# A fused eight-layer kernel: how the third attention ends, and what of the two layers behind it is made there

**Profile.** The page is one execution under the profiler, slowest core; times in us unless marked ns, Lnnn a source line. Parts: engine busy times, 40 slices in busy tenths (PEclk is TensorE's granted clock), DMA queues, the critical chain, the costliest instruction groups (busy, mean ns, idle before and its releaser), DMA issues.

```text
span 558.8 us, 8749 instructions; the slowest of 8 cores (552.8 to 558.8 us)
## 1 busy us (share of the span) xinstructions
PE 445.9 (80%) x3205; PEld 301.1 (54%) x3205; DVE 359.5 (64%) x743; ACT 270.6 (48%) x557; POOL 234.8 (42%) x288
## 2 busy tenths in 40 slices
PE   1997999978679895688788848677689699957996
PEld 0553788855434433144444434333359589846895
DVE  3345686767779994689888944687422354046776
ACT  2674364445310432789888964355452445123441
POOL 3555266323230000377777850855653200033782
PEclk9999899999778898588988677798999859976999
DMA  7972000039320007599999992500440004000000
GB/s 223 308 230 88 1 1 1 1 100 323 108 75 1 0 0 226 119 175 160 163 179 179 164 161 99 203 0 1 177 143 1 0 2 162 9 0 1 1 1 19
DMA packets 74705, 53.17 MB, mean 95 GB/s; under 512 B 69829, under 2 KB 70901, under 8 KB 72616
## 3 DMA queue, kind: packets, MB, share of 16 engines
q1 hardware_dynamic: 74664, 52.63, 39.1%
HBM read 35.58 MB, written 0.26 MB: 64 GB/s over the span
## 4 chain that ended last, share of the span: by engine, by line
PE 52%; DVE 20%; POOL 9%; issue 8%; ACT 5%; DMA 4%; SPq 1%; POOLq 0%; DVEq 0%; ACTq 0%
PE ps L380 11%; POOL arena_b L1440 4%; PE ps L1873 4%; DVE arena_a L1482 4%; PE ps L2140 3%; PE ps L1116 3%; PE ps L2147 3%; PE ps L2109 3%; DMA arena_c<-arena_b 2%; PE ps L1249 2%; PE ps L668 2%; PE ps L329 2%; PE ps L1318 2%; POOL arena_c L150 2%; PE ps L1578 1%
## 5 line engine op out<-in xcount | busy, mean ns | idle before, releaser
L1482 DVE TENSOR_SCALAR_CACHE_REDUCE arena_a<-ps,arena_c 128x1024 bf16<-128x1024 f32 x64 | 84.0, 1313 | 11.6 <-PE ps L1578 5.3
L1538 ACT ACTIVATE arena_a<-ps,arena_c 128x1024 f32<-128x1024 f32 x64 | 76.5, 1196 | 4.8 <-DVE arena_a L1482 4.8
L1578 PE MATMUL ps<-arena_c 128*128 128x512 bf16 x128 | 46.8, 460 | 15.8 <-ACT arena_a L1538 14.4
L148 POOL TENSOR_SCALAR var_e<-bn_mv 128x2 f32<-128x2 f32 x8 | 1.5, 191 | 134.2 <-DVE bn_mv L160 134.2
L1873 PE MATMUL ps<-arena_b,ctxT 128*128 128x512 f32 x104 | 52.3, 639 | 2.7 <-DVE x_res L1500 1.5
L380 PE MATMUL ps<-arena_c_r 128*128 128x256 f32 x306 | 46.8, 312 | 0.9 <-DVE arena_c_r L560 0.9
L380 PEld LDWEIGHTS ps<-arena_c_r 128*128 128x128 f32 x306 | 42.8, 215 | 3.3 <-DVE arena_c_r L560 1.1
L1440 POOL TENSOR_SCALAR arena_b<-arena_a,arena_c 128x1024 f16<-128x1024 f32 x32 | 35.8, 1119 | 3.4 <-DMA arena_c<-arena_b 0.3
L1440 POOL TENSOR_SCALAR arena_b<-arena_a 128x1024 f16<-128x1024 f32 x32 | 33.4, 1045 | 2.5
L1873 PEld LDWEIGHTS ps<-arena_b,ctxT 128*128 128x128 f32 x104 | 20.2, 207 | 21.9 <-issue 19.3
L1578 PEld LDWEIGHTS ps<-arena_c 128*128 128x128 bf16 x128 | 9.2, 104 | 41.3 <-ACT arena_a L1538 34.0
(11 more groups left out here) (321 smaller groups left out, 1066.4 us busy)
## 6 DMA issues: line engine op xcount, KB each, us to landing
arena_a<-in_m_wa SPq DMA_DIRECT2D x1, 2176.0 KB, 8.5
arena_a<-in_m_wb SPq DMA_DIRECT2D x1, 2176.0 KB, 14.5
arena_b<-in_m_w SPq DMA_DIRECT2D x1, 2176.0 KB, 10.1
ctxT<-in_ctxT SPq DMA_DIRECT2D x1, 2048.0 KB, 11.9
arena_a<-in_m_wa SPq DMA_DIRECT2D x1, 2048.0 KB, 14.7
arena_a<-in_m_wb SPq DMA_DIRECT2D x1, 2048.0 KB, 20.6
arena_a<-in_m_w SPq DMA_DIRECT2D x1, 2048.0 KB, 29.8
arena_a<-in_ctx SPq DMA_DIRECT2D x1, 2048.0 KB, 9.7
```

Source lines behind the costliest of these rows:

```text
L1482: nc.vector.tensor_scalar(scaled, score(i, half), nsq[:, j, h:h + 1], start, ALU.mult, ALU.min, accum_out=bias[:, i % 2, half:half + 1]).t ...
L1538: nc.scalar.activation(part(n, half, ex), score(n, half), ACT.Exp, scale=sq[:, j, h:h + 1], bias=bias[:, n % 2, half:half + 1], accum_out= ...
L1578: m = nc.tensor.matmul(score(n, half)[:, b * BANK:(b + 1) * BANK], a2_qT[:, h, j * P:(j + 1) * P], a2_kT[:, h // 2, (2 * half + b) * BANK: ...
```

**Timings so far.**

| | us |
|---|---|
| median of 3 runs | 564.73 (563.07 to 564.89) |
| profiled execution, its own time | 560.62 |
| its span, the slowest of 8 cores (core 3) | 558.8 |
| spans of the 8 cores | 552.8 to 558.8 |

**Reference program.**

```python
# L2_xattn: 16 heads of 16, 2048 keys
q, k, v = fq_sym(q, -1), fq_sym(k, -1), fq_sym(v, 2)      # rounded to 127 steps
attn = softmax(q @ k.T)
attn = fq_unsigned(attn)                                  # rounded to 255 steps
x = x + (attn @ v) @ Wp + bp
# L2_ffn: 256 -> 1024 -> 256
def bit_linear(x, w, b):
    x_dq = round(x * 127 / max|x|) / (127 / max|x|)
    g = mean(|w|)                                         # the weight's "size"
    w_dq = clip(round(w / g), -1, 1) * g                  # ternary weights
    return x_dq @ w_dq.T + b
x = x + bit_linear(silu(bit_linear(y, gate)) * bit_linear(y, val), out)   # y = layernorm(x)
# L3_xattn: 16 query heads, 4 key and value heads of 128, on 2048 rows of context
q = rms_norm(layernorm(x) @ Wq); k = rms_norm(ctx @ Wk); v = ctx @ Wv
x = x + (softmax(q @ k.T / sqrt(128)) @ v) @ Wo
```

**Modification.**

- The weights of the last two units (30 and 31) aren't transposed by DMA but by TensorE, in four halves of eight 128 x 128 blocks into free PSUM banks; VectorE copies three of the halves to SBUF, ScalarE one.
- The fourth attention's first two blocks of keys are projected in the end of the third attention, each as two parts between the other matmuls. Block 0 goes there through all its steps up to the turning; block 1 has its sums made during the next layer norm.
- The sizes of the first two feed-forward weights and the first two passes on weight 0 are also made there.
- The last two blocks of values go from the feed-forward to the fourth attention, one behind its query projection, one behind the second group of scores.

Lines left out are marked; the helper that makes a weight ternary is the one of before, moved out of its function, and left-out loops of the feed-forward start at block 1 where they started at 0.

```diff
-        def ln_vector(vs, k):
+        def ln_vector(vs, k, meanwhile=None):
             statistics(vs, k)
+            if meanwhile:
+                meanwhile(vs)
             vs.eng.wait_ge(ln_rstd, k + 1)
...
             scaled = hi([HALF], BF16)
+            done_slot = carve(A, 6144 + (N - 3) % EXS * CT, 6144 + ((N - 3) % EXS + 1) * CT)
+            ao, aT, o = done_slot([T, D]), done_slot([KB, TOK]), done_slot([T, D])
             START = 3.0e38
...
             on, atr, acp, pr = sem("a2_out_scaled"), sem("a2_out_turned"), sem("a2_out_copied"), sem("a2_result")
-            PVB = 7
+            PVB, AOB, RESB = 7, 5, 6
+            LAST_BANKS = 6, 2, 4, 3
+            last_v = sem("a2_last_copied")
+            FILLED = CTILES // VFILL
+            def last_copied(n, half):
+                return nT[n % DEPTH][:, half * CTILES // 2:(half + 1) * CTILES // 2, :].rearrange("p c q -> p (c q)")
             LOOP3_MADE = tuple(range(4, 4 + 4 * len(LOOP3), 4))
...
                 c = CTILES // 2
-                for n in range(N):
+                for n in range(N - 2):
                     after(sp, pv, n - DEPTH + 1)
...
                         values3_vector(EARLY3 + LOOP3_COPIED.index(i))
+                for half in range(HALVES):
+                    eng.wait_ge(vt_tn, FILLED + half + 1)
+                    eng.wait_ge(pv, N - 2 - DEPTH + 1)
+                    nc.vector.tensor_copy(last_copied(N - 2, half), banked(LAST_BANKS[half], F16)).then_inc(last_v, 1)
                 eng.wait_ge(nm[0], N)
...
                 vs.mark(nc.vector.reciprocal(tot, tot))
+                eng.wait_ge(vt_tn, FILLED + 4)
+                nc.vector.tensor_copy(last_copied(N - 1, 1), banked(LAST_BANKS[3], F16)).then_inc(last_v, 1)
                 vs.wait()
...
                 nc.vector.tensor_tensor(ao_, sums_, tot.unsqueeze(3).broadcast_to([P, T, H2, E2]), ALU.mult).then_inc(on, 1)
+                sizes_vector(vs, 0)
+                ternary(vs, 0, 0)
+                ternary(vs, 0, 1)
+                keys3_vector(vs, 0)
                 eng.wait_ge(pr, 1)
-                vs.mark(nc.vector.tensor_tensor(o, ps[:, 1, :].rearrange("p (j c) -> p j c", c=D), a2_bp.unsqueeze(1).broadcast_to([P, T, D]), ALU.add))
+                vs.mark(nc.vector.tensor_tensor(o, ps[:, RESB, :].rearrange("p (j c) -> p j c", c=D), a2_bp.unsqueeze(1).broadcast_to([P, T, D]), ALU.add))
                 vs.wait()
...
                     rounded(gs, n)
+                keys3_gpsimd(gs, 0)
...
-                eng.wait_ge(pv, N - 1)
-                scratch = nT[(N - 2) % DEPTH].rearrange("p c q -> p (c q)")
+                eng.wait_ge(nm[1], N - 1)
+                scratch = ex[:, (N - 2) % EXS, :]
                 sizes_scalar(0, scratch)
+                eng.wait_ge(vt_tn, FILLED + 3)
+                eng.wait_ge(pv, N - 1 - DEPTH + 1)
+                nc.scalar.activation(last_copied(N - 1, 0), banked(LAST_BANKS[2], F16), ACT.Copy).then_inc(vt_cp, 1)
+                sizes_scalar(1, scratch)
                 eng.wait_ge(atr, 1)
-                nc.scalar.activation(aT, ps[:, 0, :].rearrange("p (k t) -> p k t", k=KB), ACT.Copy).then_inc(acp, 1)
-                for n in (1, 2):
-                    sizes_scalar(n, scratch)
+                nc.scalar.activation(aT, ps[:, AOB, :].rearrange("p (k t) -> p k t", k=KB), ACT.Copy).then_inc(acp, 1)
+                keys3_scalar(ss, 0)
+                sizes_scalar(2, scratch)
...
                     h, j = divmod(n, T)
-                    eng.wait_ge(a2_turned[n % DEPTH], 32 * (n // DEPTH + 1))
+                    if n == N - 2:
+                        eng.wait_ge(last_v, 2)
+                    elif n == N - 1:
+                        eng.wait_ge(last_v, 3)
+                        eng.wait_ge(vt_cp, FILLED + 1)
+                    else:
+                        eng.wait_ge(a2_turned[n % DEPTH], 32 * (n // DEPTH + 1))
                     c0 = j * D + h * E2
...
-                for i in range(N + LAG):
-                    if i < N:
-                        scores(i, 0)
+                def last_turn(n, half):
+                    at = HALVES * (n - N + 2) + half
+                    bank = LAST_BANKS[at]
+                    if at == 0:
+                        eng.wait_ge(v3_cp, EARLY3 + len(LOOP3))
+                    after(eng, em, (0, HALVES * N - 2, HALVES * N - 1, HALVES * N - 2)[at])
+                    eng.wait_ge(nm[half], n + 1)
+                    for c in range(CTILES // 2):
+                        m = nc.tensor.transpose(banked(bank, F16)[:, c * P:(c + 1) * P],
+                                                n16[:, n % DEPTH, half * HALF + c * P:half * HALF + (c + 1) * P], ident_hf[:])
+                    m.then_inc(vt_tn, 1)
+                for i in range(N):
+                    scores(i, 0)
                     if 0 <= i - LAG:
                         product(i - LAG)
-                    if i < N:
-                        scores(i, 1)
+                    scores(i, 1)
                     for kb in range(KB):
...
                             values3_part(EARLY3 + LOOP3_MADE.index(i + KB - 1 - kb), kb)
+                product(N - 4)
+                last_turn(N - 2, 0)
+                last_turn(N - 2, 1)
+                product(N - 3)
+                last_turn(N - 1, 0)
+                last_turn(N - 1, 1)
+                product(N - 2)
+                product(N - 1)
+                eng.wait_ge(em, HALVES * N)
+                keys3_part(0, 0)
                 eng.wait_ge(on, 1)
...
                     for j in range(T):
-                        m = nc.tensor.transpose(ps[:, 0, kb * TOK + j * P:kb * TOK + (j + 1) * P], ao[:, j, kb * P:(kb + 1) * P], ident[:])
+                        m = nc.tensor.transpose(ps[:, AOB, kb * TOK + j * P:kb * TOK + (j + 1) * P], ao[:, j, kb * P:(kb + 1) * P], ident[:])
                 m.then_inc(atr, 1)
+                sizes_tensor(0)
+                keys3_part(0, 1)
                 eng.wait_ge(acp, 1)
...
                     for kb in range(KB):
-                        m = nc.tensor.matmul(ps[:, 1, j * D:(j + 1) * D], aT[:, kb, j * P:(j + 1) * P], a2_wp[:, kb, :],
+                        m = nc.tensor.matmul(ps[:, RESB, j * D:(j + 1) * D], aT[:, kb, j * P:(j + 1) * P], a2_wp[:, kb, :],
                                              start=kb == 0, stop=kb == KB - 1)
                 m.then_inc(pr, 1)
+                for kb in range(KB):
+                    keys3_part(1, kb)
+                sizes_tensor(1)
...
                                  ).then_inc(f2_sums, 1)
+        def sizes_tensor(part):
+            nc.tensor.wait_ge(f2_sums, SIZES[part].stop)
+            after(nc.tensor, f2_sizes, 2 * part)
+            nc.tensor.matmul(ps[:, LN_BANK, SIZES[part]], ones[:], w_sum[:, SIZES[part]], start=True, stop=True).then_inc(f2_sizes, 1)
+        def sizes_vector(vs, part):
+            n = SIZES[part]
+            vs.eng.wait_ge(f2_sizes, 2 * part + 1)
+            vs.mark(nc.vector.tensor_scalar(gw[:, n], ps[:, LN_BANK, n], 1.0 / (D * HID), 1e-5, ALU.mult, ALU.max))
+            vs.wait()
+            nc.vector.reciprocal(gw_rec[:, n], gw[:, n]).then_inc(f2_sizes, 1)
+            vs.mark(nc.vector.tensor_scalar(gw_127[:, n], gw[:, n], 1.0 / 127.0, None, ALU.mult))
+            vs.wait()
+            vs.eng.wait_ge(f2_sizes, 2 * part + 2)
+        def ternary(vs, n, step):
...
-                ln_vector(vs, 5)
+                ln_vector(vs, 5, lambda vs: keys3_vector(vs, 1))
                 eng.wait_ge(ln_xn, 5)
...
-                at = {0: [(sizes,), (ternary, 0, 0), (ternary, 0, 1)], 1: [(ternary, 0, 2), (ternary, 1, 0)], 2: [(ternary, 1, 1), (ternary, 1, 2)],
-                      3: [(gate_value, 0)], 4: [(hidden, 0), (ternary, 2, 0)], 5: [(quantised, 0), (ternary, 2, 1)],
-                      6: [(ternary, 2, 2), (gate_value, 1)], 7: [(hidden, 1), (quantised, 1)], 10: [(result, 0), (result, 1)]}
-                for b in range(KEYS3_BETWEEN):
-                    keys3_vector(vs, b)
+                def weights(n, step):
+                    ternary(vs, n, step)
+                at = {1: [(scales,), (weights, 0, 2), (weights, 1, 0)], 2: [(weights, 1, 1), (weights, 1, 2)],
+                      3: [(gate_value, 0)], 4: [(hidden, 0), (weights, 2, 0)], 5: [(quantised, 0), (weights, 2, 1)],
+                      6: [(weights, 2, 2), (gate_value, 1)], 7: [(hidden, 1), (quantised, 1)], 10: [(result, 0), (result, 1)]}
+                for b in range(1, KEYS3_BETWEEN):
+                    if b > 1:
+                        keys3_vector(vs, b)
                     for step, *where in at.get(b, []):
...
+        def keys3_part(b, kb):
+            pe = nc.tensor
+            if kb == 0:
+                after(pe, k3_read, b - 1)
+            m = pe.matmul(ps[:, keys3_bank(b), :], ctxT[:, kb, columns3(b)], a3_wk[:, kb, :], start=kb == 0, stop=kb == KB - 1)
+            if kb == KB - 1:
+                m.then_inc(k3m, 1)
```

(72 more changed lines are left out.)

**Outcome.** The edit saved 1.3% of the run time.

| | before | after |
|---|---|---|
| median of all executions, us | 564.63 (20) | 563.14 (20) |
| ratio of after to before | | 0.9873, 95% interval 0.9835 to 0.9912 |
| profiled execution, its own time and span, us | 560.62, 558.8 | 557.17, 555.2 |

The ratio leaves disturbed executions out, the medians don't: after had many of them. By the ratio the kernel is 7.2 us faster (0.0127 x 564.6). On another chip it came out at 0.9868 (0.9804 to 0.9932).

A forecast was written before the change was run, and what follows sets the result against it. Bounds: latency of queue and transposing DMA at the third attention's end, then PE's blocks and ternary weights before the feed-forward's first matmul. 1 + 5 - 0.8 = 5.2 us gained, 564.7 to 559.5 us, range 556 to 563.5.

The forecast's parts named there:

- the attention's end: End of the third attention: turning the last units on TensorE instead of by DMA ends it about 1 us earlier.
- the feed-forward: Feed-forward's start: with blocks and ternary passes moved away, first matmul 15 us behind the attention's end, so 5 us gained.
- the fourth attention: Fourth attention: gets two values blocks of 1.85 us back, one partly in an idle stretch, 0.8 us lost.
- Last rounding to last product: Third attention's end: 4.85 us of queue and DMA removed, turns, copy and a wait put in, 1.6 us gained.
- the 1.2 us in which the last copy would stand behind VectorE's small sums: Third attention's end: the last copy of turned weights waits about 1.2 us for VectorE's small sums.
- eight turns and a copy: Third attention's end: eight turns on PE and a copy replace the queue and DMA, estimated at 2 us.
- The output matmul: Third attention's end: a warmer PE might shorten its 3.74 us; not counted on.
- The first half: Third attention's end: half blocks of keys cost PE about 0.9 us each, about half of it hidden behind copies.
- The chain that was named: Feed-forward's start: the chain of keys block 2 remains ahead of the first matmul, put 15 us behind the attention's end.
- Four blocks on TensorE: Feed-forward's start before: two blocks of keys and two of values on PE, 7.38 us, named as delaying the first matmul.
- The step: Fourth attention: two moved values blocks of 1.85 us counted as cost, one partly in an idle stretch, 0.8 us lost.
- The rival in which the keys' pipeline would have set the feed-forward's end whatever starts it: Feed-forward: 5 us gain shrinks to nothing, residual 2 us later, 566.5 us; chance of slower 0.05.

**Why the prediction was right, and where its steps were not.**

The kernel was forecast to be 5.2 us faster, and 7.2 us were measured (ratio 0.9873, 0.9835 to 0.9912). The total lies in the forecast range, in part by luck: of its three terms the attention's end (1 us) was too small, the feed-forward (5 us) was right at its start and lost part behind it, and the fourth attention (0.8 us lost) wasn't borne out. The errors stand against each other, and against a delay in earlier layers that no term had.

**The main cause.** Two parts of the change carry the gain, in about equal shares. Turning the last two units' weights on TensorE takes a queue entry and a DMA (1.02 and 3.83 us in the trace of before) out of the chain between the last rounding and the last product: with the DMA put back alone the kernel took 0.9939 of before (0.991 to 0.9968) instead of 0.9873 and 0.9868, so this is worth about 3.8 us, or 2.5 against the changed kernel with only the two values blocks put back, which ran on the same chip (0.9894). The traces show 2.4 and 3.9 us of it at the attention's end (13.7 us from the last rounding to the residual with the DMA, 11.3 and 9.8 without), and 4 of 8 cores of the kernel with the DMA happened to be long in the fourth attention. The keys, sizes and ternary passes made in the attention's end bring the rest: the kernel with all but the turning took 0.9939 of before and the kernel with only the values blocks moved 1.0018, both on one chip, and 4.4 us lie between them. The intervals are 0.3 to 0.6% on either side, so the two shares are no finer than that. Their place in the trace is the stretch from the attention's residual to the first gate matmul, 20.1 us before and 15.7 after. The two values blocks, moved alone, are worth nothing that can be told: 1.0018 (0.999 to 1.0045).

**The attention's end: forecast 1 us, measured 2.2 and 3.6 in two traces.** Last rounding to last product was forecast 1.6 us shorter and is 2.2 and 2.8 shorter. The term that missed is the 1.2 us in which the last copy would stand behind VectorE's small sums: they end at 335.34, the copy starts at 336.50 and waited 1.15 us for TensorE's turns. Those took 1.72 us for the last unit's sixteen blocks at half clock (granted 0.50), and 0.61 us for eight at full clock (1.00) on a core of the second trace; eight turns and a copy had been put at 2 us, and the copy is 0.69 us on VectorE, 1.02 on ScalarE. The output matmul takes 1.89 us instead of 3.74, which the forecast named and didn't count. TensorE had waited for the DMA in before, and its granted clock from the last product to the residual was 0.50 to 0.61 (half speed, 1.2 GHz, is 0.50); in after it was 0.71 to 1.00. The half key blocks ahead of the turning and of the output matmul bring it up: with them and without the turns it was 0.62 to 0.78, and the output matmul took 1.89 us too. The first half pays 1.9 us, where the clock is still at half; 0.9 had been forecast. What stands last now on the traced core is VectorE: the bias add starts at 344.90, right behind the sizes, two ternary passes and the first key block's sum (3.7 us), while the output matmul was through at 343.8. So there this small work costs the residual 1.1 us; the start behind it comes 4.2 us earlier.

**The feed-forward's start: forecast 15 us behind the residual, measured 15.7.** The chain that was named sets it: key block 2. Its squares were there at 352.3 and its sum on VectorE came at 356.02, behind the ternary passes, then 0.96, 1.99 and 1.04 us on GpSimd, and the turning at 361.14. GpSimd's power took 1.99 us there, beside VectorE's passes on 128 x 2048, and 1.01 us for the next block, when VectorE stood idle. By the Trainium skill, SBUF — State Buffer, Who interferes with whom, a GpSimd instruction and a VectorE instruction in a two-port mode lock each other out of a shared pair of ports for a whole instruction; the 1.99 against 1.01 us agrees, but no run here shows in which mode the passes ran.

**But not the reason that was given with it.** Four blocks on TensorE were counted as a cause of the 20 us of before. Taking two of them away didn't shorten it: with only the two values blocks moved, the first gate matmul came 21.5 us behind the residual, and with the two put back into the kernel after it came at 15.8. On most cores of before their length didn't set the start: on 11 of 16 the first two took 5.1 to 5.8 us, against 3.70 on the traced core, and the start came at 19.8 to 20.0 us all the same, behind GpSimd's steps. On 3 of 16 it did: the first two took 6.7 to 6.8 us near half clock (0.53 on the one whose chain was read, and they stand in it), and the start came at 23.6 to 23.7.

The 1.4 us lost without the values blocks go with one matmul group. The projection of key block 2 stands in the chain (read on two cores) between GpSimd's steps on block 0 and those on block 2. It took 1.88 us on 14 of 16 cores of before (clock 1.00 on the one looked at) and 2.99 to 3.62 on all 8 cores of the kernel with less work ahead of it (0.62 and 0.50 on two cores). The values blocks had filled part of TensorE's idle time.

**What the forecast left out: the half clock behind a gap.** After's TensorE stands idle for 5.5 us ahead of the first gate matmul, which takes 2.8 us instead of 1.89 (2.7 to 3.6 on 16 cores), and two later key blocks took 3.4 and 3.5 us instead of 1.9. From that matmul to the feed-forward's residual it is 36.3 us instead of 34.6 and 34.8. So 4.2 us gained at the start became 2.8.

**The fourth attention: forecast 0.8 us lost, and nothing was lost.** The step took the two moved blocks for pure cost. They stand where TensorE waits for ScalarE's exponentials. With nothing there (two traces of before, two of after with the values blocks put back, 32 cores) the granted clock from the first scores to the first product was 0.50 to 0.85, and 15 cores took 53.7 us or more from the first scores to the residual; all 15 had 0.81, and the cores with less clock in the gap (0.50, 0.68) were short, as those with 0.84. With the moved blocks, or with spare matmuls of the same size whose results nothing reads (five traces, 40 cores), it was 0.95 to 1.00, and 6 cores took over 51 us: TensorE's own work holds the clock up to the first product, and mostly, not always, behind it. How low it falls in the gap doesn't tell how long the layer gets. Yet that spare work left the total at 1.0004 (0.9973 to 1.0035). Part of it is given back up to the end: cores that were short in this layer took 64.8 to 68.2 us for the last one, cores that were long 64.8 to 66.8. The total is also set by the slowest core alone, and before's cores were mixed. After against after with the blocks put back, on one chip, is 0.9868 to 0.9911, 2.4 us in favour of the move, inside the intervals. So the layer is shorter on more cores (34 of 40 under 51 us, against 17 of 32), and spare work alone does it on 8 of 8; that this adds to the total is not shown.

The Trainium skill, TensorE: Matmul & The Clock Gate, Part 1, says that the clock is at half rate behind idleness and at full rate behind sustained work, and that how many matmuls run slow differs between runs of one kernel. The cores of before agree, 9 long and 7 short with the same instructions; core 7 took 48.8 us in one trace and 53.8 in the other.

The rival in which the keys' pipeline would have set the feed-forward's end whatever starts it fell: the start came 4.2 us earlier and the end of the layer 2.8 us.

**Open.** In 14 of 16 cores in the two traces of after the attention began at 236.8 to 238.7 us, where the two traces of before have it at 230.4 to 237.4 and 14 of those 16 cores below 234. The code up to there is the same, and the mean clock between 160 and 220 us was 0.77 to 0.78 on the late cores (two of before's among them), against 0.88 to 0.93 on the others. After with the values blocks back had it on 2 of 8 cores in one trace and none in the other, after with the DMA back on none of 8. Why is not known. It hides 4 to 5 us of the stages' gain of 8 us in the two spans shown, and the single terms can't be checked against the totals more closely than that. Which of the moved keys, sizes and ternary passes carries the 4.4 us was not tried apart.

**What to carry to other kernels.**

At the end of a pipelined loop there is no next unit to hide a transfer behind: turn the last units with an engine, even where the DMA is right for all the others. Before work is taken off TensorE to shorten a stretch, see how long a second path is that another engine sets, and what TensorE does in the idle time: here taking two blocks away made the stretch 1.4 us longer, since a block left in the chain took 3.0 to 3.6 us instead of 1.9. When small work is put ahead of the last step on a waiting engine, look at that engine's order: the two ternary passes and a sum took the output matmul's place as what stands last.

**What the runs showed of the hardware that was not expected.**

- Two projections of 1.9 us each, whose results nothing reads, shortened a layer from 53.7 us or more (9 of 16 cores in two traces of before) to 50.4 or less on all 8 cores of one chip, at no cost in the total.
- With two 1.9 us blocks taken out ahead of it, the same projection in the feed-forward took 2.99 to 3.62 us on 8 of 8 cores, against 1.88 on 14 of 16: less work, and a later start by 1.4 us.
- Of 32 cores with an unfilled gap, those with a granted clock of 0.81 in it took 50.7 us or more for the layer (15 of 17 took 53.7 or more), and those with 0.50, 0.68 or 0.84 took 48.8 to 50.2.
- A copy of 128 x 1024 f16 out of PSUM took 0.69 us on VectorE and 1.02 us on ScalarE.
- GpSimd's power on 128 x 4 took 1.01 us beside an idle VectorE, 1.02 beside its bias and residual adds, and 1.99 beside its ternary passes.
